# Scores of the self-attention on 32x64 array tiles, probabilities side by side, and a new order of the steps

## The chip, the cores and the metric

The program runs on one core of a Trainium2 chip. The metric is the device time of one execution in microseconds (us). The kernel before takes 731.3 us, the median of three runs (731.15 to 731.71).

## The reference

One decoder block works on x, 128 sequences of 64 tokens with 128 features (8192 tokens), in fp32:

```python
x = layernorm(x + self_attention(x))              # 16 heads of 8, 4 groups of k and v, rope, causal
x = layernorm(x + cross_attention(x, ctx_1024))   # 16 heads of 8, strided mask
x = layernorm(x + moe(x))                         # 4 experts, the best one alone, gelu, 128-512-128
```

In the self-attention q and k pass through two low-rank products each, heads are rotated by position, scores are `q @ k.T * 8**-0.5`, what lies ahead of a token is set to minus infinity, and the softmax over 64 keys weights v. Four query heads share one k and one v.

## The kernel before

The 8192 tokens are 64 tiles of 128, so one tile holds two whole sequences (b = 0, 1). Each engine (TensorE, ScalarE, VectorE, GpSimd, and SyncE for loads) has its own function `step(t, k, i)`, in which the instructions stand in a fixed order written out by hand; there is no planner at run time. In step t an engine does a piece of work for several tiles at once: the projection for tile t, the scores of tile t-1, the probability products of t-2, and so on, up to the scatter of tile t-12. Waits are counts on semaphores, one for each result (`after(eng, S.name, u)` waits for that result of tile u; `after_last` takes the one of several users of a bank that the order puts last). `steps` runs 16 steps unrolled, a loop over blocks of 8, and SKEW (12) further steps in which the pipeline runs empty.

The eight PSUM banks ps0 to ps7 are shared by hand. The self-attention goes like this. The projection of tile t (L394) gives q, k (rotated or to be) and v in ps1. VectorE multiplies by cosines and sines (rc L715, rs L724 and L725). GpSimd adds the two in two instructions of 64 rows each (qkp, L985 and L994), into a padded layout with slots of 32 columns: 8 columns for either sequence, 16 columns that hold a pattern loaded at the start. By this pattern the causal mask comes out of the score product itself. TensorE transposes five blocks (k at L473 into ps4, four of q at L489 into ps7). VectorE adds the two halves of k (kf, L814), GpSimd lays it out four times under a group mask (kfm, L1028), ScalarE copies q back (qT_s, L655, 512 columns). Four products of 128x128 with 256 columns give the scores of 16 heads, two in ps0 (L414, L415) and two in ps1 (L448, L449).

The softmax goes two ways. For ps0 VectorE takes eight maxima over 512 columns (L757) and ScalarE takes eight exponentials with a bias each (L632, L650). For ps1 VectorE takes the maxima (L802) and subtracts them (sm, L832), and ScalarE takes one exponential over 512 columns (L659). Both halves are transposed (L420, L519, four each, both in ps2), copied by ScalarE (pT0 L619, pT1 L663), and multiplied with v: sixteen products with 64 columns on column tiles of 32 (L465), v laid out with a column of ones in vb (four copies, L607). The result is copied (o_s, L645), transposed (L499), divided (L845, L865), and projected (L409, L429).

The cross-attention and the gate follow over the steps t-3 to t-9: queries and keys (L425, L433, L434), the part over five keys (s5, d5, e5, w5), the part over the other direction (Z, pd, PT, U), the output (L399, L400, L439), the norms (x1 L861, x2 L742), the choice of the expert, and the counts (base, L749), by which GpSimd scatters each row to its expert's region in DRAM (L1011). When all rows lie there, the expert stage runs over 19 blocks of 512 rows; its functions are `block_step`, and the change renames its banks only.

At the start SyncE loads the weights, the constants, the two padded buffers qkp (L307), four buffers vb (L309) and four small ones, and then three loads a step: xT of tile t, x of tile t-1, the context of tile t-1 (L319, L323, L327).

Of the kernel before, what the change touches and what calls it, by code (L numbers as in the profile page):

```python
# [15 lines left out]
P = 128  # L16
# [5 lines left out]
G = KVH  # L22
# [11 lines left out]
SKEW = 12  # L34
LEAD = 16
RESIDUAL_LAG = 1
CONTEXT_LAG = 1
# [15 lines left out]
for _name, _w in [("ident", P), ("cos", QKW), ("sin", QKW), ("gmask", G), ("mask5", 5 * H), ("tokmask", 1), ("hmask", H),  # L53
                  ("drow", P), ("dmask", P), ("hdmask", P), ("cmat", P), ("wconst", 4 * H), ("rank", EXPERTS), ("ebase", EXPERTS),
                  ("tri", P), ("ones", P), ("tokid", UNROLL), ("jidx", 32), ("jrow", 32), ("esub", EXPERTS), ("upto", EXPERTS * EXPERTS), ("half", UNROLL), ("idstep", 1),
                  ("qkpad", (R + 1) * P), ("vpad", P)]:
# [14 lines left out]
def constants():  # L71
# [18 lines left out]
    g, s = p // SLOT, p % SLOT  # L90
    put("gmask", ((g[:, None] == np.arange(G)) | (s[:, None] >= 16)).astype(np.float32))
# [27 lines left out]
    qk = np.zeros((P, R + 1, G, SLOT), np.float32)  # L119
    row = 16 * np.arange(G)[:, None] + np.arange(16)[None, :]  # L120
    qk[:, :R, :, 16:] = (pos[:, None, None] == row)[:, None]
    qk[:SEQ, R, :, 16:] = np.where(np.arange(SEQ)[:, None, None] > row, NEG, 0.0)
    put("qkpad", qk.reshape(P, -1))
# [49 lines left out]
def build(nc, x, xT_in, cT_in, consts, wqaT, wqb, wkvaT, wkvb, wsmall, brow, brows, wpack, out):  # L173
# [5 lines left out]
    with ExitStack() as ctx:  # L179
# [6 lines left out]
        def sem(name):  # L186
# [13 lines left out]
        drow16, dmask16 = sb("drow16", [P, P], BF16), sb("dmask16", [P, P], BF16)  # L200

        xT, vb, cT, x1T, prodT, Z = (ring(n, 4, [P, P]) for n in ("xT", "vb", "cT", "x1T", "prodT", "Z"))
        U, cxT, x2T = (ring(n, 4, [P, P]) for n in ("U", "cxT", "x2T"))
        x_in, xb, att, attT, x1p, x1 = (ring(n, 4, [P, E]) for n in ("x_in", "xb", "att", "attT", "x1p", "x1"))
        x1b, V, cs, x2p = (ring(n, 4, [P, E]) for n in ("x1b", "V", "cs", "x2p"))
        rc, rs = (ring(n, 2, [P, QKW]) for n in ("rc", "rs"))
        qkp = ring("qkp", 2, [P, (R + 1) * P])
        qT_s = ring("qT_s", 2, [P, R * P])
        kf = ring("kf", 4, [P, SEQ])  # L210
        kfm = ring("kfm", 2, [P, G * SEQ])
        nmx0, nmx1 = (ring(n, 4, [P, H // 2]) for n in ("nmx0", "nmx1"))
        sm0, pr0, pr1, pT0, pT1 = (ring(n, 2, [P, H * SEQ // 2]) for n in ("sm0", "pr0", "pr1", "pT0", "pT1"))
# [5 lines left out]
        QK, PT = (ring(n, 2, [P, 2 * P]) for n in ("QK", "PT"))  # L219
# [9 lines left out]
        ipos = ring("ipos", 2, [P, 4], I32)  # L229

# [16 lines left out]
        bA, bE, bC, bD = ps0, ps4, ps2, ps5  # L247
        hid = [ps1, ps6, ps7, ps3]

        names = """qkv rc rs vb qkp0 qkp1 kT kf qT qTc kfm s0 max0 sub0  # L250
            exp0 pT0 pTc0 s1 max1 exp1a exp1b pT1 pTc1 pv oc oT rden attn
            attT attTc wout xb x1p st1 mv1 ve1 rstd1 x1 x1b x1T x1Tc q2
            q2c kv kc vc prodT Z sc s5 m5 d5 e5 sum5 r5 w5
            cs sd nm pd rdn PT PTc od U cx cxc wo x2p st2
            mv2 ve2 rstd2 x2 x2T x2Tc gate LG gm ge gr gt oh rank
            pe4 base pj rp ipos id
# [35 lines left out]
        def _(sp):  # L292
# [11 lines left out]
            qlo, qhi = _C["qkpad"]  # L304
# [64 lines left out]
        def _(pe):  # L369
# [16 lines left out]
            pe.wait_ge(S.setup_v, 10)  # L386
            pe.wait_ge(pads_loaded, 160)

            def step(t, k, i):
                u, s = t, k  # L390
                if live(u):
                    after_dma(pe, xT_loaded[s % 4], turn(i, s, 4))
                    after_last(pe, (S.sub0, u - 2), (S.vb, u - 1), (S.sub0, u - 3), (S.vb, u - 2))
                    mm(ps1[:, 0:QKW + G * DH], xT[s % 4][:], wqkv[:], start=True, stop=True).then_inc(S.qkv, 1)  # L394
                u, s = t - 6, k - 6
                if live(u):
                    after(pe, S.cs, u)
                    after(pe, S.U, u)
                    mm(ps3[:, 0:P], U[s % 4][:], PT[s % 2][:, 0:P], start=True, stop=False)  # L399
                    mm(ps3[:, 0:P], cs[s % 4][:], K.ident, start=False, stop=True).then_inc(S.cx, 1)  # L400
                u, s = t - 4, k - 4
                if live(u):
                    after_last(pe, (S.qTc, u + 3), (S.vc, u), (S.x1Tc, u - 1), (S.qTc, u + 2), (S.vc, u - 1), (S.x1Tc, u - 2))
                    after(pe, S.x1, u)
                    tr(ps7[:, 0:P], x1[s % 4][:], K.ident).then_inc(S.x1T, 1)
                u, s = t - 3, k - 3
                if live(u):
                    after(pe, S.attn, u)
                    tr(ps6[:, 0:P], att[s % 4][:], K.ident).then_inc(S.attT, 1)  # L409
                u, s = t - 1, k - 1  # L410
                if live(u):
                    after(pe, S.qTc, u)
                    after(pe, S.kfm, u)
                    mm(ps0[:, 0:256], qT_s[s % 2][:, 256:384], kfm[s % 2][:], start=True, stop=True)  # L414
                    mm(ps0[:, 256:512], qT_s[s % 2][:, 384:512], kfm[s % 2][:], start=True, stop=True).then_inc(S.s1, 1)  # L415
                u, s = t - 2, k - 2
                if live(u):
                    after_last(pe, (S.pTc1, u), (S.LG, u - 6), (S.pTc0, u - 1), (S.pTc1, u - 1), (S.LG, u - 7), (S.pTc0, u - 2))
                    for q in range(4):
                        m = tr(ps2[:, q * P:(q + 1) * P], pr0[s % 2][:, q * P:(q + 1) * P], K.ident)  # L420
                    m.then_inc(S.pT0, 1)
# [679 lines left out]
```

## Time and profile before

| | |
|---|---|
| median of three runs | 731.3 us |
| profiled execution | 731.2 us |
| its span, first to last instruction | 729.2 us |
| busy: TensorE, VectorE, ScalarE, GpSimd | 664.9, 576.5, 522.4, 460.3 us |
| weight loads of TensorE | 540.8 us |
| first projection, start of rc for the last tile, counts complete | 15.22, 492.48, 538.30 us |
| first product of the expert stage | 552.08 us |

The span has two stages: the attention stage up to the counts, which takes nearly three quarters of it, and the expert stage from 552 us on. In the views that follow, PE is TensorE's matmul, PEld its weight load, DVE VectorE, ACT ScalarE, POOL GpSimd, SPq the queue of loads that SyncE issues. Ends of matmuls are modelled, and rows of one engine may overlap at their ends; the distance from one start to the next says more of what a row costs in a row of work.

### The profile page before, as it was taken

The numbers are of one execution on the slowest core, as the hardware profiler recorded it, in microseconds if no ns is written. First come the engines' busy times: TensorE is split into PE (matmuls) and PEld (weight loads), VectorE is DVE, ScalarE is ACT, GpSimd is POOL, SyncE is SP. The second block draws the span as 40 slices with busy tenths as digits, with TensorE's granted clock in tenths as the row PEclk, the third lists the DMA queues.
The fourth block names the chain that finished last, engine by engine and source line by source line (L and its number), as shares of the span: only waits on it lengthen the run. The fifth ranks groups of instructions, "written<-read, shape, count | busy, mean of one in ns | idle before, by whom it ended". The sixth has DMA issues, their size and how long they took to land. (4 is left out here: it accounts for less than half of the span.)

```text
span 729.2 us, 20549 instructions
## 1 busy us (share of the span) xinstructions
PE 664.9 (91%) x6116; PEld 540.8 (74%) x6116; DVE 576.5 (79%) x2432; ACT 522.4 (72%) x1870; POOL 460.3 (63%) x821
## 2 busy tenths in 40 slices
PE   2999999999999999999999999999726999999970
PEld 1789999999999999999999999998513444444430
DVE  1589999999999999999999999999731556655550
ACT  0799999999999999999999999999302433333320
POOL 1355667777777777777777677676650465666563
PEclk9999999999999999999999999999956999999995
DMA  5101011111111110110110110120035444444210
GB/s 184 30 28 31 25 35 38 34 39 35 34 36 33 33 40 29 33 40 29 33 39 29 36 36 29 39 70 8 17 98 164 132 131 121 142 119 135 63 36 11
DMA packets 41228, 41.46 MB, mean 57 GB/s; under 512 B 7181, under 2 KB 32820, under 8 KB 41056
## 3 DMA queue, kind: packets, MB, share of 16 engines
q1 hardware_dynamic: 36704, 32.40, 15.0%
q0 software_dynamic: 4480, 8.53, 3.5%
q8 instruction: 20, 0.33, 0.2%
q14 instruction: 24, 0.20, 0.1%
HBM read 30.49 MB, written 11.20 MB: 57 GB/s over the span
## 5 line engine op out<-in xcount | busy, mean ns | idle before, releaser
L676 ACT ACTIVATE gl<-ps,wr 128x512 f32<-128x512 f32 x76 | 52.1, 687 | 93.4 <-PE ps L541 92.4
L1051 POOL DMA_INDIRECT out<-on,ids x76 | 74.9, 986 | 56.6 <-issue 53.6
L1011 POOL DMA_INDIRECT routed_rows<-x,ipos x64 | 67.7, 1058 | 56.2 <-POOL x L1008 54.0
L541 PE MATMUL ps<-xrT,wr 128*128 128x512 f32 x152 | 74.1, 612 | 0.9 <-DVE xrT L944 0.9
L545 PE MATMUL ps<-gl,wr 128*128 128x512 f32 x152 | 68.4, 593 | 0.0
L632 ACT ACTIVATE pr<-ps,nmx 128x64 f32<-128x64 f32 x256 | 61.2, 348 | 1.4 <-DVE nmx L757 1.4
L650 ACT ACTIVATE pr<-ps,nmx 128x64 f32<-128x64 f32 x256 | 59.8, 324 | 0.0
L985 POOL TENSOR_TENSOR qkp<-rc,rs 64x160 f32<-64x160 f32 x64 | 33.0, 516 | 34.1 <-DVE rs L725 34.1
L1033 POOL TENSOR_TENSOR rstd<-ve,cst 128x1 f32<-128x1 f32 x64 | 36.9, 577 | 27.5 <-DVE ve L853 27.5
L948 DVE TENSOR_SCALAR on<-rr,mv,rstd 128x128 f32<-128x128 f32 x76 | 21.2, 343 | 37.5 <-POOL rstd L1046 37.5
L541 PEld LDWEIGHTS ps<-xrT,wr 128*128 128x128 f32 x152 | 28.4, 197 | 30.2 <-issue 28.3
L545 PEld LDWEIGHTS ps<-gl,wr 128*128 128x128 f32 x152 | 27.5, 190 | 27.7 <-issue 27.7
L607 ACT COPY vb<-ps 64x16 f32<-64x16 f32 x256 | 42.5, 166 | 5.3 <-DVE rs L725 1.5
L1001 POOL TENSOR_TENSOR prodT<-QK 128x128 f32<-128x128 f32 x64 | 30.4, 475 | 24.3 <-ACT QK L615 23.5
L1023 POOL TENSOR_TENSOR rstd<-ve,cst 128x1 f32<-128x1 f32 x64 | 36.7, 573 | 13.4 <-DVE ve L810 13.4
L802 DVE TENSOR_REDUCE nmx<-ps 128x8 f32<-128x512 f32 x64 | 42.2, 660 | 2.5 <-PE ps L449 2.5
L832 DVE TENSOR_TENSOR sm<-ps,nmx 128x512 f32<-128x512 f32 x64 | 43.5, 680 | 0.0
L663 ACT COPY pT<-ps 128x512 f32<-128x512 f32 x64 | 37.6, 587 | 7.8 <-PE ps L519 3.6
L1028 POOL TENSOR_TENSOR kfm<-kf,cst 128x256 f32<-128x256 f32 x64 | 38.8, 606 | 5.5 <-DVE kf L814 5.5
L465 PE MATMUL ps<-pT,vb 128*32 128x64 f32 x2048 | 41.9, 222 | 0.0
L757 DVE TENSOR_REDUCE nmx<-ps 128x8 f32<-128x512 f32 x64 | 40.1, 627 | 2.0 <-PE ps L415 1.9
L659 ACT ACTIVATE pr<-sm 128x512 f32<-128x512 f32 x64 | 40.9, 638 | 0.3 <-DVE sm L832 0.3
(172 smaller groups left out, 2394.7 us busy)
## 6 DMA issues: line engine op xcount, KB each, us to landing
wr<-wpack SPq DMA_DIRECT2D x19, 514.5 KB, 3.5
xr<-routed_rows SPq DMA_DIRECT2D x19, 264.0 KB, 2.8
xT<-xT_in SPq DMA_DIRECT2D x64, 64.0 KB, 1.9
x_in<-x SPq DMA_DIRECT2D x64, 64.0 KB, 1.8
cT<-cT_in SPq DMA_DIRECT2D x64, 64.0 KB
routed_rows<-padrows SPq DMA_DIRECT2D x7, 264.0 KB, 2.3
out<-on,ids POOLq DMA_INDIRECT x76
cst<-consts SPq DMA_DIRECT2D x1, 1129.0 KB, 5.3
```

Of the source, the lines that this page charges most:

```text
L465: m = mm(ps6[SLOT * z:SLOT * (z + 1), (2 * half + bb) * SEQ:(2 * half + bb + 1) * SEQ], vb[s % 4][:, SLOT * (2 * bb + gp):SLOT * (2 * bb + ...
L541: mm(hid[fc][:], hw_[:, fc * P:(fc + 1) * P], xrT[(k - 1) % 2][:], start=True, stop=True).then_inc(S.h_ps, 1)
L545: m = mm([bC, bD][(k - 1) % 2][:], hw_[:, FF + fc * E:FF + (fc + 1) * E], hg[:, fc, :], start=(fc == 0), stop=(fc == FC - 1))
L607: m = cp(vb[s % 4][64 * g2:64 * g2 + 64, bb * 64:(bb + 1) * 64] .rearrange("p (gp z) -> p gp z", gp=2)[:, :, g2 * 16:g2 * 16 + DH], ps1[64 ...
L632: m = nc.scalar.activation(pr1[s % 2][:, h * SEQ:(h + 1) * SEQ], ps0[:, h * SEQ:(h + 1) * SEQ], ACT.Exp, bias=nmx1[s % 4][:, h:h + 1])
L650: m = nc.scalar.activation(pr1[s % 2][:, h * SEQ:(h + 1) * SEQ], ps0[:, h * SEQ:(h + 1) * SEQ], ACT.Exp, bias=nmx1[s % 4][:, h:h + 1])
L659: nc.scalar.activation(pr0[s % 2][:], sm0[s % 2][:], ACT.Exp).then_inc(S.exp0, 1)
L676: nc.scalar.activation(gl[(k - 1) % 2][:, fc, :], hid[fc][:], ACT.Gelu, bias=wr[(k - 1) % 4][:, FF + FC * E + fc:FF + FC * E + fc + 1]).th ...
L802: V.tensor_reduce(nmx0[s % 4][:], ps1[:].rearrange("p (h k) -> p h k", k=SEQ), AX.X, ALU.max, negate=True).then_inc(S.max0, 1)
L832: tt(sm0[s % 2][:].rearrange("p (h k) -> p h k", k=SEQ), ps1[:].rearrange("p (h k) -> p h k", k=SEQ), nmx0[s % 4][:].unsqueeze(2).broadcas ...
L1011: Q.indirect_dma_start(xs, bass.IndirectOffsetOnAxis(ipos[s // 4 % 2][:, (s % 4):(s % 4) + 1], 0), x2[s % 8][:], None, bounds_check=DUMMY ...
L1051: Q.indirect_dma_start(out, bass.IndirectOffsetOnAxis(ids[(k - 2) % 4][:, q:q + 1], 0), on[(k - 2) % 4][:, q, :], None, bounds_check=TOKEN ...
```

## The change

The scores are computed in another layout. q stays in 128 columns (four query heads of a group r, by four groups of 8, by 8 features) and is transposed at once; k (32 columns) is copied four times beside itself by ScalarE (kr) and transposed at once. GpSimd lays the transposed k out under the group mask for both sequences (kx, 512 columns). The causal mask is now written into the bank by a product in bf16 (identity times mask), and the scores are added to it: eight products, each with 32 rows (one r) and 64 columns (one sequence) of the array and 256 columns moving, four r into four banks. Each bank holds 256 columns. VectorE takes four maxima over 256 columns and two subtractions over 256; ScalarE takes eight exponentials with bias for two banks and one over 512 columns for the other two, as before. The two transposed halves of the probabilities lie side by side in one buffer pT, so that one product of the probabilities has 128 columns for both: eight instead of sixteen. VectorE's reduction kf and the padded buffers qkp are gone.

All else is computed as before, but each engine's `step` has a new order, each result has another distance from tile t, and the banks are dealt out anew. The distances, in steps behind t:

| result | before | after |
|---|---|---|
| projection, rope, transposes of q and k | 0 | 0 |
| scores, maxima, exponentials | 1 | 1 (the one over 512 columns: 2) |
| transposes of probabilities, their copies, products | 2 (second half's transposes: 1) | 3 |
| o transposed, att, projection, x1p | 2, 3 | 4 |
| x1; context keys and values; queries, sc, sd | 3; 3; 4 | 5; 5; 6 |
| e5, w5, pd | 5 | 7 |
| PT, od, U, cx, wo, x2p | 5, 6 | 8 |
| x2, its transpose | 7 | 9 |
| gate; rank, counts | 7; 8, 9 | 10; 11 |
| scatter (SKEW) | 12 | 14 |
| loads: x, context | 1, 1 | 0, 3 |

The orders after, in the names of the results:

- TensorE: PT, oT, qkv, gate, q2, pT0, od, pT1, masks, rank, scores, attT, cx, sc, pv, wout, wo, x1T, sd, x2T, qT, kv
- ScalarE: QK of k, PT, e5, V, pd, QK of q, pT0, pT1, vb, ex0, attT, kr, cxT, exp2, o_s, exp3, x1T, x2T, qTk
- VectorE: rden, mv1, rc, LG, att, ve1, sum5, rdn, rs, Z, mv2, U, r5, ve2, x1, maxima 2 1 3, s5, sub1, x2, m5, x1p, x2p, w5, maximum 0, d5, st1, sub0, nm, st2; the routing in between
- GpSimd: rstd1, prodT, qk, rstd2, x1b, xb, scatter, kx, cs

The diff, cut to its core. Removed lines stand in the functions printed above; of the reordered lines, those with the new operations and their waits are shown.

```diff
-SKEW = 12
+SKEW = 14
-RESIDUAL_LAG = 1
-CONTEXT_LAG = 1
+RESIDUAL_LAG = 0
+CONTEXT_LAG = 3
+    put("gmask", (p[:, None] // DH % G == np.arange(G)).astype(np.float32))
+    put("causal", np.where(np.arange(SEQ)[None, :] > pos[:, None], NEG, 0.0))
-        bA, bE, bC, bD = ps0, ps4, ps2, ps5
-        hid = [ps1, ps6, ps7, ps3]
+        bA, bE, bC, bD = ps2, ps4, ps6, ps3
+        hid = [ps1, ps5, ps7, ps0]
-            for i in range(2):
-                sp.dma_start(qkp[i][:], consts[:, qlo:qhi]).then_inc(pads_loaded, 16)
-            for i in range(4):
+            for i in range(8):
                 sp.dma_start(vb[i][:], consts[:, vlo:vhi]).then_inc(pads_loaded, 16)
...
+                u, s = t - 1, k - 1
+                if live(u):
+                    after_last(pe, (S.pd, u - 6), (S.sub1, u - 1), (S.pd, u - 7), (S.sub1, u - 2))
+                    mm(ps0[:, 0:G * SEQ], ident16[:], mask16[:], start=True, stop=False).then_inc(S.mk1, 1)
+                u, s = t - 1, k - 1
+                if live(u):
+                    after_last(pe, (S.attn, u - 3), (S.exp3, u - 1), (S.attn, u - 4), (S.exp3, u - 2))
+                    mm(ps2[:, 0:G * SEQ], ident16[:], mask16[:], start=True, stop=False).then_inc(S.mk3, 1)
...
+                    after(pe, S.kx, u)
+                    for bb in range(2):
+                        for r, bank in enumerate([ps5, ps0, ps6, ps2]):
+                            m = mm(bank[SEQ * bb:SEQ * (bb + 1), 0:G * SEQ], qTk[s % 2][SLOT * r:SLOT * (r + 1), SEQ * bb:SEQ * (bb + 1)],
+                                   kx[s % 2][SLOT * r:SLOT * (r + 1), G * SEQ * bb:G * SEQ * (bb + 1)], start=False, stop=True)
+                    m.then_inc(S.scores, 1)
...
+                                m = mm(ps3[SLOT * z:SLOT * (z + 1), 0:2 * P].rearrange("p (y b q) -> p y b q", y=2, b=2)[:, :, bb],
+                                       vb[s % 8][:, SLOT * (2 * bb + gp):SLOT * (2 * bb + gp + 1)],
+                                       pT[s % 2][:].rearrange("p (y r g b q) -> p y r g b q", y=2, r=R // 2, g=2, b=2)[:, :, r2, gp, bb], start=True, stop=True)
...
+                    after_last(pe, (S.oc, u - 3), (S.pTc0, u - 3), (S.qTc, u - 1), (S.oc, u - 4), (S.pTc0, u - 4), (S.qTc, u - 2))
+                    after(pe, S.kr, u)
+                    tr(ps3[:, 0:P], qk[s % 2][:, 0:P], K.ident)
+                    tr(ps3[:, P:2 * P], kr[s % 4][:], K.ident).then_inc(S.qT, 1)
...
+                u, s = t, k
+                if live(u):
+                    after(act, S.qk, u)
+                    cp(kr[s % 4][:].rearrange("p (r z) -> p r z", r=R), qk[s % 2][:, P:QKW].unsqueeze(1).broadcast_to([P, R, G * DH])).then_inc(S.kr, 1)
...
+                    cp(qTk[s % 2][:], ps3[:, 0:2 * P]).then_inc(S.qTc, 1)
...
+                u, s = t - 1, k - 1
+                if live(u):
+                    after(dve, S.scores, u)
+                    V.tensor_reduce(nmx2[s % 4][:], ps6[:, 0:G * SEQ].rearrange("p (h k) -> p h k", k=SEQ), AX.X, ALU.max, negate=True).then_inc(S.max2, 1)
...
+                    tt(sm0[s % 2][:, 256:512].rearrange("p (h k) -> p h k", k=SEQ), ps0[:, 0:G * SEQ].rearrange("p (h k) -> p h k", k=SEQ),
+                       nmx1[s % 4][:].unsqueeze(2).broadcast_to([P, G, SEQ]), ALU.add).then_inc(S.sub1, 1)
...
+                    after(pool, S.rs, u)
+                    tt(qk[s % 2][:].rearrange("p (m c j) -> p c m j", c=2, j=DH // 2), rc[s % 2][:].rearrange("p (c m j) -> p c m j", c=2, j=DH // 2),
+                       rs[s % 2][:].rearrange("p (c m j) -> p c m j", c=2, j=DH // 2), ALU.add).then_inc(S.qk, 1)
...
+                    after(pool, S.qTc, u)
+                    tt(kx[s % 2][:].rearrange("p (b g k) -> p b g k", b=2, g=G), qTk[s % 2][:, P:2 * P].rearrange("p (b k) -> p b k", b=2).unsqueeze(2).broadcast_to([P, 2, G, SEQ]),
+                       K.gmask.unsqueeze(1).unsqueeze(3).broadcast_to([P, 2, G, SEQ]), ALU.mult).then_inc(S.kx, 1)
```

## Rows read from the trace of the kernel before

**Rows 1.** Windows: stretch, us, then busy us (count) of PE, PEld, DVE, ACT, POOL
```profile
200.00:300.00 100.00, 100.00 (x1141) 92.51 (x1140) 96.36 (x419) 94.29 (x360) 73.02 (x143) 1.00 0.11 34
```

**Rows 2.** Timeline of TensorE over one tile: start, duration, instruction
```profile
299.84 0.60 PE L420 MATMUL ps<-cst,pr 128*128 128x128 f32 x4
...
301.50 0.60 PE L448 MATMUL ps<-kfm,qT_s 128*128 128x256 f32 x2
...
302.37 0.27 PE L454 MATMUL ps<-cst,w 128*128 128x128 f32 x1
...
302.68 0.65 PE L465 MATMUL ps<-pT,vb 128*32 128x64 f32 x32
303.26 0.33 PE L473 MATMUL ps<-cst,qkp 128*128 128x128 f32 x1
...
304.02 0.63 PE L489 MATMUL ps<-cst,qkp 128*128 128x128 f32 x4
304.49 0.39 PE L494 MATMUL ps<-V,PT 128*128 128x128 f32 x2
...
304.93 0.22 PE L504 MATMUL ps<-dmask,drow 128*128 128x128 bf16 x1
304.99 0.44 PE L505 MATMUL ps<-QK,Z 128*128 128x128 f32 x2
...
307.56 0.60 PE L420 MATMUL ps<-cst,pr 128*128 128x128 f32 x4
```

**Rows 3.** Timeline of ScalarE in the same tile
```profile
302.87 0.45 ACT L641 COPY PT<-ps 128x256 f32<-128x256 f32 x1
303.46 0.37 ACT L645 COPY o_s<-ps 128x256 f32<-128x256 f32 x1
303.73 0.93 ACT L650 ACTIVATE pr<-ps,nmx 128x64 f32<-128x64 f32 x4
304.69 0.58 ACT L655 COPY qT_s<-ps 128x512 f32<-128x512 f32 x1
305.17 0.64 ACT L659 ACTIVATE pr<-sm 128x512 f32<-128x512 f32 x1
305.90 0.58 ACT L663 COPY pT<-ps 128x512 f32<-128x512 f32 x1
306.38 0.27 ACT L585 ACTIVATE e<-d 128x80 f32<-128x80 f32 x1
306.68 0.27 ACT L589 COPY cxT<-ps 128x128 f32<-128x128 f32 x1
```

**Rows 4.** Groups by line: busy us, mean ns of one, idle before it
```profile
L832 DVE TENSOR_TENSOR sm<-ps,nmx 128x512 f32<-128x512 f32 x64 | 43.5, 680 | 0.0
L802 DVE TENSOR_REDUCE nmx<-ps 128x8 f32<-128x512 f32 x64 | 42.2, 660 | 2.5 <-PE ps L449 2.5
L742 DVE SCALAR_TENSOR_TENSOR x<-x2p,mv,rstd 128x128 f32<-128x128 f32 x64 | 33.5, 523 | 1.9 <-POOL rstd L1033 1.9
L861 DVE SCALAR_TENSOR_TENSOR x<-x1p,mv,rstd 128x128 f32<-128x128 f32 x64 | 22.1, 345 | 1.0 <-POOL rstd L1023 1.0
L814 DVE TENSOR_REDUCE kf<-ps 128x64 f32<-128x128 f32 x64 | 18.5, 289 | 6.0 <-PE ps L473 2.0
L1028 POOL TENSOR_TENSOR kfm<-kf,cst 128x256 f32<-128x256 f32 x64 | 38.8, 606 | 5.5 <-DVE kf L814 5.5
```

**Rows 5.** Timelines of VectorE and of GpSimd at 299.7 us
```profile
299.70 0.63 DVE L742 SCALAR_TENSOR_TENSOR x<-x2p,mv,rstd 128x128 f32<-128x128 f32 x1
...
299.67 0.51 POOL L985 TENSOR_TENSOR qkp<-rc,rs 64x160 f32<-64x160 f32 x1 [0.27 <-DVE rs L725]
```

**Rows 6.** Timeline of the start, SyncE's queue of loads
```profile
7.74 2.80 SPq L309 DMA_DIRECT2D vb<-consts  x4
```

**Rows 7.** Timeline of VectorE: the last tile enters, its counts are in
```profile
492.48 0.32 DVE L715 TENSOR_TENSOR rc<-ps,cst 128x160 f32<-128x160 f32 x1
...
538.30 0.15 DVE L749 TENSOR_TENSOR base<-ps,base 128x4 f32<-128x4 f32 x1
```

More of the change, by code:

```diff
@@ L406, in step @@
                 u, s = t - 3, k - 3
                 if live(u):
-                    after(pe, S.attn, u)
-                    tr(ps6[:, 0:P], att[s % 4][:], K.ident).then_inc(S.attT, 1)
+                    after_last(pe, (S.qTc, u + 2), (S.oc, u - 1), (S.pTc0, u - 1), (S.qTc, u + 1), (S.oc, u - 2), (S.pTc0, u - 2))
+                    for q in range(4):
+                        m = tr(ps3[:, q * P:(q + 1) * P], pr0[s % 2][:, q * P:(q + 1) * P], K.ident)
+                    m.then_inc(S.pT0, 1)
@@ new lines, in step @@
+                u, s = t - 8, k - 8
+                if live(u):
+                    after(pe, S.PTc, u)
+                    mm(ps4[:, 0:E], PT[s % 2][:, P:2 * P], V[s % 4][:], start=True, stop=True).then_inc(S.od, 1)
+                u, s = t - 3, k - 3
+                if live(u):
+                    after_last(pe, (S.vc, u - 3), (S.x1p, u - 2), (S.attTc, u - 2), (S.pTc1, u - 1), (S.vc, u - 4), (S.x1p, u - 3))
+                    for q in range(4):
+                        m = tr(ps1[:, q * P:(q + 1) * P], pr1[s % 2][:, q * P:(q + 1) * P], K.ident)
+                    m.then_inc(S.pT1, 1)
@@ L410, in step @@
                 u, s = t - 1, k - 1
                 if live(u):
[L412 to L421, printed above, removed]
@@ L481, in step @@
-                u, s = t - 7, k - 7
-                if live(u):
-                    after(pe, S.x2Tc, u)
-                    mm(ps2[:, 0:EXPERTS], x2T[s % 4][:], W.Wg, start=True, stop=True).then_inc(S.gate, 1)
-                u, s = t, k
-                if live(u):
-                    after_last(pe, (S.vc, u - 3), (S.x1Tc, u - 4), (S.qTc, u - 1), (S.vc, u - 4), (S.x1Tc, u - 5), (S.qTc, u - 2))
-                    for r in range(R):
-                        m = tr(ps7[:, r * P:(r + 1) * P], qkp[s % 2][:, r * P:(r + 1) * P], K.ident)
-                    m.then_inc(S.qT, 1)
@@ L491, in step @@
-                u, s = t - 5, k - 5
-                if live(u):
-                    after(pe, S.PTc, u)
-                    mm(ps3[:, 0:E], PT[s % 2][:, P:2 * P], V[s % 4][:], start=True, stop=True).then_inc(S.od, 1)
-                u, s = t - 2, k - 2
-                if live(u):
-                    after(pe, S.oc, u)
-                    for rp in range(R // 2):
-                        m = tr(ps6[:, rp * P:(rp + 1) * P], o_s[s % 2][:, rp * P:(rp + 1) * P], K.ident)
-                    m.then_inc(S.oT, 1)
@@ L624, in step @@
-                u, s = t - 7, k - 7
+                    after(act, S.pv, u)
+                    cp(o_s[s % 2][:], ps3[:, 0:R * SEQ]).then_inc(S.oc, 1)
+                u, s = t - 1, k - 1
+                if live(u):
+                    after(act, S.max3, u)
+                    for h in range(4):
+                        m = nc.scalar.activation(pr1[s % 2][:, 256 + h * SEQ:256+(h + 1) * SEQ], ps2[:, h * SEQ:(h + 1) * SEQ], ACT.Exp, bias=nmx3[s % 4][:, h:h + 1])
+                    m.then_inc(S.exp3, 1)
@@ L646, in step @@
-                u, s = t - 1, k - 1
-                if live(u):
-                    after(act, S.exp1a, u)
-                    for h in range(4, 8):
-                        m = nc.scalar.activation(pr1[s % 2][:, h * SEQ:(h + 1) * SEQ], ps0[:, h * SEQ:(h + 1) * SEQ], ACT.Exp, bias=nmx1[s % 4][:, h:h + 1])
-                    m.then_inc(S.exp1b, 1)
+                    cp(x2T[s % 4][:], ps6[:, 0:P]).then_inc(S.x2Tc, 1)
                 u, s = t, k
```

655 lines of the change are left out of this document (313 added, 342 removed).

## The prediction

> **What bounds the kernel now.** I read the view of busy time in windows first. In a hundred microseconds out of the middle of the attention stage the four engines are nearly full: TensorE 100.00, VectorE 96.36, ScalarE 94.29, GpSimd 73.02 [rows 1]. Three engines within six per cent of each other mean that the busy share alone can't say which one sets the pace, so the second view is TensorE's timeline over one tile. There the reader is to look at the starts, not at the durations (the ends are modelled and overlap): from the four transposes of line 420 at 299.84 to the same line at 307.56 is 7.72 us, and each group starts as soon as the columns of the one before have gone through [rows 2]. For instance two score products of 256 columns fill 301.50 to 302.37, and four transposes fill 304.02 to 304.49. TensorE has no hole in the tile; it sets 7.72 us a tile.
>
> The third view is ScalarE's timeline of the same tile, read for holes. The copy of PT starts at 302.87 and the next one only at 303.46, 0.59 later, while the copy of o_s, which has the same shape, lets the next start after 0.27: 0.32 is waiting. The exponential of line 659 starts at 305.17, is 0.64 long, and the next starts 0.73 later: 0.09 more [rows 3]. So ScalarE needs about 7.72 - 0.41 = 7.31 us a tile and waits for the rest. VectorE is busy for 0.9636 x 7.72 = 7.44 us a tile [rows 1]; its rows overlap a little at their ends, so this is its need from above. The order is then: TensorE 7.72, VectorE at most 7.44, ScalarE 7.31.
>
> **TensorE, step by step.** All per tile, from starts [rows 2].
> Removed: four score products on the whole array, two pairs of 0.87, 1.74 us. Five transposes of qkp: four in 0.47, the fifth of the same shape 0.12, 0.59 us.
> Added: two transposes (q, and k repeated), 2 x 0.12 = 0.24. Four mask products in bf16 with 256 columns: the row of line 504 shows one with 128 columns in 0.06 (304.93 to 304.99), so 0.12 each and 0.48 together; from below 4 x 0.06 = 0.24, from above 0.87, as if they were fp32 passes.
> Added: the eight score products on 32x64 tiles. Each is two passes, and a pass with 256 columns takes 0.87/4 = 0.22 on the whole array. If all eight tiles run at once, two rounds: 0.44. No row of before shows row tiles at work. The nearest one is the probability product of line 465 on column tiles: 32 passes of 64 columns would be 32 x 64/256 x 0.22 = 1.76 us one after another and take 0.58 (302.68 to 303.26), so at least three run at once. Bounds: 0.44 with eight at once, 0.88 with four, 3.5 with none. I take 0.44, plus 0.15 for going into tiled mode and out of it: two transposes ahead of line 465 take 0.31 instead of 0.24, which is 0.07 for one way. Sum 0.59.
> The probability products: sixteen with 64 columns become eight with 128. The columns streamed are the same, so I give them nothing: 0.58 before and after. What they save is weight loads, and those lie beside the passes.
> TensorE after: 7.72 - 1.74 - 0.59 + 0.24 + 0.48 + 0.59 = 6.70 us; with the upper bounds of scores and masks 7.53. It stops being the bound, and the cover that it gave to ScalarE and VectorE is gone: what is late next is one of these two.
>
> The Trainium skill, page "TensorE: Matmul & The Clock Gate", section "Part 3: Packing small matmuls", states that four row tiles together ran 3.07 times as fast as one after another, and row and column tiles together 10.6 times with sixteen tiles. No run here shows row tiles. At 3.07 of 4 the scores would be an estimated 0.57 instead of 0.44 by that page, and TensorE 6.83, still under the other two.
>
> **ScalarE.** The copy of qT shrinks from 512 to 256 columns: from 0.48 (304.69 to 305.17) to the 0.27 of o_s. A new copy lays k out four times (kr, 128x128, SBUF to SBUF): the nearest row is the exponential of line 585, also out of SBUF, 0.30 from start to start; from below half of the 256-column copy, 0.14 [rows 3]. All else is the same set of instructions in another order. 7.31 - 0.21 + 0.30 = 7.40; from below 7.24.
>
> **VectorE.** Two row maxima over 512 columns become four over 256. A maximum over 512 takes 660 ns, a reduction over 128 columns takes 289 [rows 4]; 256 columns are a third of the way between them, 289 + 371/3 = 413, times four is 1.65, which is 0.33 more than two of 660. The subtraction over 512 (680 ns) becomes two over 256: at least 2 x 0.34, so 0 to 0.15 more. The reduction kf (289 ns) goes. Net +0.04 to +0.19 in busy time, of which some overlaps, since short rows follow each other. I take +0.06: 7.44 + 0.06 = 7.50. From below: the update x2 of line 742 takes 523 ns and the same operation with the same shape in line 861 takes 345 [rows 4]; this 0.18 is a collision with GpSimd (below) and can go with the new order, which gives 7.32, and overlapping ends would give up to 0.1 more, 7.2.
>
> **GpSimd** isn't near the bound, 73.02 of 100 [rows 1]. The two half-height sums qkp become one, and kfm (256 columns, 606 ns [rows 4]) becomes kx with 512, about 1.1 us. The scatter DMA stays, one a tile, two steps later in its queue. SP issues the same three loads a tile, the residual one step earlier and the context two steps later; none is waited for today, since TensorE has no hole [rows 2].
>
> **New waits.** Each of the eight accumulators gets other users, so TensorE's mask products wait for the readers of the tile before: pd (ScalarE) on the bank ps0, att (VectorE) on ps2. Behind them on TensorE stand scores, and the maxima on VectorE wait for these. From pd to the exponentials on ScalarE there are some 3 us of ScalarE's own work in its new order (q2, two copies of pT at 0.48, four of vb, an exponential at 0.64, more copies), while mask, scores and one maximum need 0.48 + 0.59 + 0.41 = 1.5. I give these waits nothing; where they bite, it is the rival "new loop".
>
> **The sum.** Pace after: VectorE 7.50 or ScalarE 7.40, both nearly full; I take 7.47. 64 tiles x (7.72 - 7.47) = 16.0 us less.
> Start: SP issues four more loads of vb at 2.80/4 = 0.70 each [rows 6], +2.8, and two of qkp fewer; between 0 and +2.8 I take +1.5.
> End: the last tile enters at 492.48 and its counts are in at 538.30 [rows 7], 45.8 us over nine steps, 5.1 a step. The change lengthens this way to eleven steps: +10 at most; but the tile also passes more light steps at the start, where the pipeline isn't full, which can take back all of it. I take +3.5.
> The expert stage keeps its code; only banks are renamed: 0.
> Sum: -16.0 + 1.5 + 3.5 = -11.0. The profiled execution took 731.2 (span 729.2, 2.0 around it), 0.1 under the median of 731.3: 731.2 - 11.0 = 720.2, say **720**.
>
> **Rivals.**
> *Everything relaxes.* With TensorE at 6.7 nothing holds VectorE back, and it reaches 7.2, as ScalarE does with its lower bound of 7.24: 64 x 0.49 = 31, less 5 for start and end: 705. For it: 0.41 of ScalarE's waiting is waiting for TensorE. Against: two engines at 97% hardly ever run without holes.
> *VectorE meets GpSimd more often* (the slower side). An update of x2 that starts at 299.70 takes 0.63 instead of the 345 ns of its like, and a sum on GpSimd starts at 299.67 and runs for 0.51 [rows 5]: 0.29 for one meeting. VectorE has five such operations a tile (Z, x1, x2, w5, d5), and kx is nearly twice as long as kfm. One meeting a tile more than now makes VectorE 7.50 + 0.29 = 7.79: 64 x 0.07 + 5 = 9.5 slower, 741. It decides from a pace of 7.64 on, where the gain no longer pays for start and end. The Trainium skill, page "GPSIMD Engine Reference", section "Key points", says that the two engines share their SBUF interfaces and that VectorE's instructions with two SBUF inputs contend; the row agrees, with 0.29.
> *Row tiles don't run together* (the change doesn't do what it says). If only the two column tiles run side by side, the scores take 8 x 0.22 = 1.76 + 0.15, TensorE 8.0: 64 x 0.3 + 5 = 24 slower, 755. With none together, 3.5, far over 800. Against: column tiles do run together in [rows 2].
> *A new loop through the banks.* A wait of 0.15 to 0.2 a tile that no engine's work covers makes the pace 7.65, about 731.
>
> **How the numbers follow.** Forecast, pace 7.35 to 7.6, 712 to 728: 0.50. Everything relaxes: 0.17. VectorE and GpSimd: 0.15. Row tiles: 0.10. New loop: 0.08, on both sides of the time of before. A measurement of this kernel tells about 0.2%, 1.5 us, from no change. Faster: 0.50 + 0.17 + 0.04 = 0.71; within 0.2%: 0.06, out of the new loop and the edges of its neighbours; slower: 0.23. The range 704 to 741 leaves out the row tiles and half of the edges at either end.
>
> **What would show it.** Right: in the middle of the stage TensorE's timeline shows holes, the pace is 7.35 to 7.6, ScalarE and VectorE are at 97% or more, the eight score products start within two rounds of 0.22, and the probability products still take some 0.58. Wrong: the score passes start 0.22 apart each; the two-input operations of VectorE are longer than 345 ns beside kx; ScalarE and VectorE both show holes, ended by TensorE's mask products; or the last tile takes over 55 us from entry to counts.

## The result and the profile after

The changed kernel takes 729.72 us (median of 20 runs, 727.9 to 733.57), the kernel before 731.65 beside it (20 runs, 730.93 to 732.2): a ratio of 0.998 with a 95% interval of 0.9971 to 0.9989. That is 1.9 us faster, where 11 were forecast. The profiled execution of the changed kernel took 729.65 us, its span is 727.8. The difference is at the edge of what these measurements can tell from none, so the question is not what the change brought but where the expected gain went.

The first view is the pace, read from one instruction that every tile has once: the product rc, which VectorE does on a tile when it enters. The rows are the entries of tiles 25 and 57, in the timelines of VectorE, 32 tiles apart, first of the kernel before:

```profile
190.24 0.31 DVE L715 TENSOR_TENSOR rc<-ps,cst 128x160 f32<-128x160 f32 x1
...
438.48 0.31 DVE L715 TENSOR_TENSOR rc<-ps,cst 128x160 f32<-128x160 f32 x1
```

and of the changed kernel:

```profile
181.20 0.29 DVE L729 TENSOR_TENSOR rc<-ps,cst 128x160 f32<-128x160 f32 x1
...
427.62 0.29 DVE L729 TENSOR_TENSOR rc<-ps,cst 128x160 f32<-128x160 f32 x1
```

248.24/32 = 7.76 us a tile before, 246.42/32 = 7.70 after: hardly a gain. But the single steps of the changed kernel are not alike. Most take 7.05 to 7.75, 7.38 in the mean, and five of them take 9.98, 9.55, 9.49, 9.97 and 9.49. These five are eight tiles apart, where VectorE's loop over eight steps jumps back to its start. The second view is the timeline at one of the five, VectorE and TensorE together (last in brackets: the idle time ahead of the instruction and what ended it):

```profile
363.83 0.26 DVE L720 RECIPROCAL rden<-ps 128x16 f32<-128x16 f32 x1 [2.25 <-issue]
...
364.25 0.15 DVE L733 TENSOR_TENSOR LG<-ps,bg_b 128x4 f32<-128x4 f32 x1
...
364.46 0.28 PE L426 MATMUL ps<-mask,ident 128*128 128x256 bf16 x1 [1.66 <-DVE LG L733]
```

The reader is to see that VectorE stands still for 2.25 us and waits for no other engine ("issue"), at the first instruction of its loop, and that TensorE's mask product then waits 1.66 us for VectorE. Over the whole run the view of waits has it five times:

```profile
DVE rden L720 <- issue: 9.9, 5, 2.3
```

The page of the changed kernel, its line of the granted clock in 40 slices and its queue of code:

```profile
PEclk9999999999999999999989999999656999999995
...
q14 instruction: 48, 0.39, 0.2%
```

and the same two lines of the kernel before:

```profile
PEclk9999999999999999999999999999956999999995
...
q14 instruction: 24, 0.20, 0.1%
```

Queue 14 moved 48 packets of 0.39/48 MB = 8 KB instead of 24. In the kernel before none of them falls between 183 and 501 us; in the changed one some five come with every turn of the loop. The clock has a dent in the 21st slice, right behind one of the stalls, and it falls earlier at the end. No run below without stalls has such a dent in the middle of the stage; of the runs with stalls some have none either, so it doesn't come with every stall. Three windows (columns as in [rows 1]; after the engines come the granted clock, 1.00 for 2.4 GHz, the DMA share and GB/s):

```profile
200.00:300.00 100.00, 95.22 (x1071) 80.98 (x1070) 96.17 (x456) 94.73 (x386) 73.63 (x133) 1.00 0.12 35
...
366.30:373.20 6.90, 6.90 (x43) 6.39 (x44) 4.82 (x19) 4.66 (x18) 3.54 (x6) 0.51 0.03 11
...
519.90:537.60 17.70, 11.57 (x48) 8.51 (x47) 8.82 (x47) 2.96 (x11) 9.01 (x17) 0.50 0.05 16
```

The first answers to [rows 1]: no engine is at 100 any more. The second follows the stall at 363.8, in which TensorE too had stood idle: for 6.9 us TensorE runs at the lower level (0.51, 1.2 GHz), and that step takes 9.71 us, 2.3 over the mean of 7.38. The third is the end of the attention stage at half clock.

The end itself, in the timeline of all engines: the last tile enters at 478.91, its counts are in at 537.66 (this answers to [rows 7]), and between them is one step of the drain, from one x2p to the next:

```profile
478.91 0.29 DVE L729 TENSOR_TENSOR rc<-ps,cst 128x160 f32<-128x160 f32 x1
...
520.77 0.29 DVE L852 TENSOR_TENSOR x2p<-ps,x1b 128x128 f32<-128x128 f32 x1
520.98 0.29 DVE L855 SCALAR_TENSOR_TENSOR w<-e,cst,r 128x80 f32<-128x80 f32 x1
...
522.05 0.37 ACT L588 COPY PT<-ps 128x256 f32<-128x256 f32 x1 [0.16 <-PE ps L386]
...
522.47 0.80 PE L416 MATMUL ps<-V,PT 128*128 128x128 f32 x2
...
523.72 0.80 PE L464 MATMUL ps<-PT,U 128*128 128x128 f32 x2 [0.33 <-DVE U L781]
...
524.97 0.27 ACT L637 COPY cxT<-ps 128x128 f32<-128x128 f32 x1 [1.91 <-PE ps L465]
...
525.29 0.80 PE L492 MATMUL ps<-wsm,cxT 128*128 128x128 f32 x2 [0.35 <-ACT cxT L637]
...
526.13 0.29 DVE L852 TENSOR_TENSOR x2p<-ps,x1b 128x128 f32<-128x128 f32 x1 [0.92 <-PE ps L492]
...
537.66 0.15 DVE L808 TENSOR_TENSOR base<-ps,base 128x4 f32<-128x4 f32 x1
```

58.75 us from entry to counts, against 45.82 in [rows 7]: 12.9 more. A step of the drain is a chain w, PT, od, U, cx, wo, x2p through one PSUM bank and takes 5.36 us.

The account, by the profiled executions. Pace without the jumps 7.38 instead of 7.76, over 63 steps: 23.9 us less. Light steps at the start (the first entries and the last ones against 63 steps at that pace): 1.9 less. Start of the first tile, 16.31 to 16.09: 0.2 less. Five jumps: 48.48 - 38.72 (the same steps in a run without stalls, below) = 9.8 more, and the step at half clock, less what other steps gain, 2.6 more: 12.4. Entry to counts: 12.9 more. The expert stage with the way to it: 0.8 less; its clock is back at the higher level at 557.5 instead of 559.5, which fits, but no run takes it by itself. Sum: -23.9 - 1.9 - 0.2 + 12.4 + 12.9 - 0.8 = -1.5; the spans differ by 1.4.

### The profile page after: what moved, and what is told of

It is laid out like the page before. It is cut to its first block and busy times, and to the rows that moved or that the text cites. A ratio compares the mean times of both kernels' runs of the same rounds, so it can differ in the third digit from the quotient of the medians.

```text
span 727.8 us, 19447 instructions
## 1 busy us (share of the span) xinstructions
PE 637.2 (88%) x5668; PEld 478.1 (66%) x5668; DVE 559.6 (77%) x2562; ACT 513.5 (71%) x1934; POOL 454.0 (62%) x757
## 5 line engine op out<-in xcount | busy, mean ns | idle before, releaser
L1023 POOL TENSOR_TENSOR kx<-qTk,cst 128x512 f32<-128x512 f32 x64 | 66.6, 1041 | 51.5 <-ACT qTk L665 48.5
L652 ACT ACTIVATE pr<-ps,nmx 128x64 f32<-128x64 f32 x256 | 62.5, 367 | 0.0
L642 ACT ACTIVATE pr<-ps,nmx 128x64 f32<-128x64 f32 x256 | 60.0, 328 | 2.2 <-DVE nmx L812 2.2
L618 ACT COPY vb<-ps 64x16 f32<-64x16 f32 x256 | 42.6, 166 | 14.1 <-DVE rs L764 10.5
L452 PE MATMUL ps<-kx,qTk 32*64 32x256 f32 x1024 | 45.4, 412 | 0.9 <-POOL kx L1023 0.8
L464 PE MATMUL ps<-PT,U 128*128 128x128 f32 x128 | 31.1, 325 | 15.9 <-DVE U L781 15.5
L481 PE MATMUL ps<-pT,vb 128*32 128x128 f32 x1024 | 42.1, 283 | 0.0
L411 PE MATMUL ps<-cst,pr 128*128 128x128 f32 x256 | 38.9, 275 | 1.4 <-ACT qTk L665 1.4
L997 POOL TENSOR_TENSOR qk<-rc,rs 128x160 f32<-128x160 f32 x64 | 34.9, 546 | 8.3 <-DVE rs L764 8.3
L421 PE MATMUL ps<-cst,pr 128*128 128x128 f32 x256 | 38.9, 275 | 0.0
```

The costliest lines, as they stand in the source:

```text
L452: m = mm(bank[SEQ * bb:SEQ * (bb + 1), 0:G * SEQ], qTk[s % 2][SLOT * r:SLOT * (r + 1), SEQ * bb:SEQ * (bb + 1)], kx[s % 2][SLOT * r:SLOT * ...
L481: m = mm(ps3[SLOT * z:SLOT * (z + 1), 0:2 * P].rearrange("p (y b q) -> p y b q", y=2, b=2)[:, :, bb], vb[s % 8][:, SLOT * (2 * bb + gp):SL ...
L618: m = cp(vb[s % 8][64 * g2:64 * g2 + 64, bb * 64:(bb + 1) * 64] .rearrange("p (gp z) -> p gp z", gp=2)[:, :, g2 * 16:g2 * 16 + DH], ps7[64 ...
L642: m = nc.scalar.activation(pr1[s % 2][:, h * SEQ:0+(h + 1) * SEQ], ps6[:, h * SEQ:(h + 1) * SEQ], ACT.Exp, bias=nmx2[s % 4][:, h:h + 1])
L652: m = nc.scalar.activation(pr1[s % 2][:, 256 + h * SEQ:256+(h + 1) * SEQ], ps2[:, h * SEQ:(h + 1) * SEQ], ACT.Exp, bias=nmx3[s % 4][:, h:h ...
L1023: tt(kx[s % 2][:].rearrange("p (b g k) -> p b g k", b=2, g=G), qTk[s % 2][:, P:2 * P].rearrange("p (b k) -> p b k", b=2).unsqueeze(2).broa ...
```

## The experiments

**Is it VectorE's jump?** The theory: at the jump the code of VectorE's loop is loaded anew, and VectorE waits for it. One rival is a wait that comes round every eight tiles, such as the eight-deep rings. In this run all 78 steps of VectorE are written out, so that it has no jump; rings and waits are as they were.

```
-        def steps(eng, step):
+        def steps(eng, step, flat=False):
+            if flat:
+                for t in range(TILES + SKEW):
+                    step(t, t % UNROLL, t // UNROLL)
+                return
...
-            steps(dve, step)
+            steps(dve, step, flat=True)
```

> The changed kernel with VectorE's 78 steps written out one behind the other, so that VectorE has no jump back; every other engine keeps its loop, and no instruction that computes is changed. Theory F (at each of the five jumps back VectorE waits 1.8 to 2.3 us for its code): the five steps of 9.5 to 10 us fall to 7.4, 5 x 2.1 = 10 us are won, and the clock drop behind one of them (2.3 us) may go too; time 717 to 720. Rival W (a wait that comes round with the eight-deep rings of buffers): the five long steps stay, time 729 to 730.

Measured: 717.75 us, ratio to before 0.9808 (0.9788 to 0.9828). The five steps take 7.74 each. Code is loaded here too, one packet every 24.5 us, and costs nothing: it runs ahead of a straight program. The rings are not it.

**Length or place?** VectorE's loop has 311 instructions in the kernel before and 329 in the changed one (counted in the programs). First the loop of before was made longer than the changed one, by three one-element memsets in each step:

```
+                if not isinstance(t, int):
+                    for f in range(3):
+                        V.memset(fill[:, 3 * k + f:3 * k + f + 1], 0.0)
```

> The kernel before with three one-element memsets at the head of each VectorE step inside the loop (24 a turn, 311 instructions become 335; about 0.1 us a tile, and VectorE waits 0.28 us a tile there). Theory F with a limit on the length of the loop body (311 fits, 329 doesn't): stalls of about 2 us of VectorE at the five jumps, of which TensorE's queue of work hides little: 736 to 742, and code loads for each turn in the DMA record. Rival W, or the theory that only the place of the code counts: no stall at the jumps, 731 to 733.

Measured: 731.26 us, 0.9998 (0.9988 to 1.0007), no stall, 24 packets on queue 14. A loop of 335 instructions can do without loading, so length alone is not it. Then the changed kernel's loop was left alone and moved, by 64 one-element memsets ahead of it:

```
+            for f in range(64):
+                V.memset(fill[:, f:f + 1], 0.0)
             steps(dve, step)
```

> The changed kernel with 64 one-element memsets ahead of VectorE's first step (about 2 us of VectorE before the first tile, 4 KB more code in front of the loop; the loop itself unchanged). If the place of the loop's code decides whether it stays loaded: the five stalls go and the time is 720 to 722. Theory F by length, and rival W: the five stalls stay, 729 to 732.

Measured: 717.30 us, 0.9811 (0.9795 to 0.9827), with 23 packets on queue 14. The entries of tiles 25 and 57 in VectorE's timeline:

```profile
179.19 0.29 DVE L730 TENSOR_TENSOR rc<-ps,cst 128x160 f32<-128x160 f32 x1
...
415.28 0.29 DVE L730 TENSOR_TENSOR rc<-ps,cst 128x160 f32<-128x160 f32 x1
```

236.09/32 = 7.38 us: every step is as fast as the undisturbed ones of the changed kernel. Instructions that do nothing made the kernel 12.4 us faster. Two more runs ask what the place is counted in; the first has 128 memsets in the same spot, the second 80 ahead of VectorE's loop in the kernel before.

> The changed kernel with 128 memsets in front of VectorE's loop instead of 64. With the steps written out, one packet of 8 KB (queue 14: 48 packets, 0.39 MB) is loaded every 24.5 us, which is 3.3 steps of some 41 instructions, 137 of them: about 60 bytes each. If what counts is how many 8 KB packets the loop's code is spread over, a shift by 128 instructions puts it back to the same place within a packet: the stalls are there again, jump steps of 9.5 to 10 us, and the time is 728 to 731. If any shift by some dozens of instructions heals it, or the length of the code in front, it stays at 716 to 719.

> The kernel before with 80 memsets in front of VectorE's loop, which does nothing else. Counted in instructions, VectorE's loop begins 35 later in the kernel before than in the changed one, and is 311 long instead of 329. If a loop is loaded anew at each jump when its code is spread over one packet of 8 KB (some 128 instructions) too many, this shift puts the loop of before where that of the changed kernel stands (35 + 80 = 115, near 128), and it gets the stalls that it never had: five steps 1.5 to 2.1 us longer, 738 to 742 us, with some 24 packets more on queue 14. If the place within a packet has nothing to do with it, or the loop of 311 is short enough at any place, 731 to 732.

Measured: with 128 the stalls are back (steps of 9.88, 9.59, 9.61, 9.49, 9.50; 49 packets): 731.65 us, 0.9995 (0.9981 to 1.0009). The kernel before with 80 gets the stalls that it never had: 741.89 us, 1.0144 (1.0127 to 1.0161). Its first instruction of the loop, in the groups by line, and its queue 14 on the page:

```profile
L716 DVE TENSOR_TENSOR rc<-ps,cst 128x160 f32<-128x160 f32 x64 | 20.4, 319 | 15.0 <-issue 10.9 <-PE ps L395 3.8
```

```profile
q14 instruction: 49, 0.40, 0.2%
```

The Trainium skill, page "Runtime: NRT & Kernel Launch", section "Instruction fetch mechanics", says that an engine prefetches its code purely in sequence, in blocks of 16 KiB or 256 instructions, at a cost that is mostly hidden. The same section says that a taken branch to code outside the two blocks at hand makes the engine wait for a fetch. The runs agree with both: in the run with the steps written out the loading costs nothing that can be seen, and at a jump back of these loops it costs some 2 us. They differ on the block, and the measurement decides: the packets have 8 KB, and against blocks of 256 a loop of 329 instructions lies over one block more in only 72 neighbouring places, so that no shift and a shift by 128 could not both be among them.

**What makes the end so long?** One cause was the clock. In this run the drain steps 68 to 71 get three idle bf16 products each behind PT, od, cx and wo, in a bank that is free there, to keep TensorE from pausing:

```
+            def warm(t):
+                if isinstance(t, int) and t >= 68:
+                    for _ in range(3):
+                        mm(ps2[:, 0:G * SEQ], ident16[:], mask16[:], start=True, stop=True)
...
                     tr(ps4[:, P:2 * P], pd[s % 2][:], K.ident).then_inc(S.PT, 1)
+                    warm(t)
```

> The changed kernel with three idle bf16 products of 256 columns behind PT, od, cx and wo in the steps 68 to 71, into a bank that nobody reads any more, so that TensorE has work while it waits. If the halved clock of TensorE makes the steps of the emptying pipeline 5.36 us long: clock at 1.0 there, steps of 4.3 to 4.8, four steps, 2 to 4 us less, 726 to 728. If the chain of eight results from PT to x2p on four engines makes them so long: steps of 5.2 to 5.6 with or without the clock, 729 to 731.

Measured: 726.08 us, 0.9935 (0.9917 to 0.9953); the jumps stall as before. The granted clock stays at the higher level up to 530.4, and the last step of the drain, in VectorE's timeline, takes 4.35 instead of 5.36 us:

```profile
520.80 0.29 DVE L861 TENSOR_TENSOR x2p<-ps,x1b 128x128 f32<-128x128 f32 x1
...
525.15 0.29 DVE L861 TENSOR_TENSOR x2p<-ps,x1b 128x128 f32<-128x128 f32 x1 [0.73 <-PE ps L500]
```

Entry to counts is 55.51 instead of 58.75, so lifting the halved clock gives back 3.2. The kernel before ends at the lower level too, which its window shows (columns as in [rows 1]):

```profile
526.00:538.30 12.30, 6.77 (x26) 4.98 (x26) 5.13 (x26) 1.58 (x7) 6.24 (x11) 0.50 0.05 16
```

What that costs the kernel before was not measured. So the clock has at most 3.2 of the 12.9, and the 9.7 or more that stay fit two more steps of some 5 us. Together with the 64 memsets:

> The changed kernel with the 64 one-element memsets in front of VectorE's loop and the three idle bf16 products behind each of PT, od, cx and wo in the drain steps. If the two gains are independent (the place of the loop's code, the clock in the drain), they add up: 717.3 - 3.6 = 713.7 us, last-tile entry to counts 54 to 55.5 us. Rival: with the stalls gone the clock falls only at 506.5, 17 us ahead of the counts, so that little of the drain is left to gain: 716 to 717.5 us.

Measured: 714.96 us, 0.9765 (0.9749 to 0.9782); entry to counts 55.54. The gains add, less 1.3 us: the end had been 57.27 without the stalls already, so that the clock had less to give.

**Which engine sets the pace now?** Two runs on the kernel with VectorE's steps written out (717.75), each with one more instruction a step that nobody waits for: a memset on VectorE, a copy on ScalarE.

```
+                V.memset(fill[k][:], 0.0)
```

> The changed kernel with VectorE's steps written out and one more instruction a step on VectorE that nobody waits for, a memset of 128x256. It asks whether VectorE has room. If VectorE alone sets the pace, the pace rises by nearly all that the memset takes from its start to the next start (0.15 to 0.3 us by its size): 717.75 + 64 x 0.15 to 0.3 = 727 to 737. If ScalarE sets it, VectorE has 0.1 us or more of room a tile: 718 to 723. If neither is the bound but the round trips among the engines, less than half of it shows.

```
+                cp(fill[k][:], K.ident)
```

> The same with one more 128x128 copy, SBUF to SBUF, a step on ScalarE that nobody waits for, 0.15 to 0.2 us from start to start like kr. If ScalarE sets the pace, it rises by nearly all of it: 717.75 + 64 x 0.15 = 727 to 731. If VectorE alone sets it, 718 to 721. If both are full, about the whole of it shows here and in the run with the memset.

Measured: 724.61 us with the memset (0.9897, 0.988 to 0.9913), 716.82 with the copy (0.9793, 0.9777 to 0.981). From entry to entry over 32 tiles 7.46 and 7.38 us, where the kernel without either has 7.38. ScalarE takes a copy of 0.20 us from start to start without a trace: it has that much room. On VectorE 0.285 us turn into 0.08 a tile and 6.9 us in all. That is less than half, which the expectation had named as the sign that neither engine alone is the bound. A part of the reason is in the groups by line of the run with the memset:

```profile
L774 DVE TENSOR_TENSOR Z<-QK,cst 128x128 f32<-128x128 f32 x64 | 27.8, 435 | 1.0 <-ACT QK L608 0.8
...
L720 DVE MEMSET fill<- 128x256 f32 x78 | 21.2, 272 | 4.0 <-DMA w<-consts 3.7
```

Z takes 435 ns there and 550 without the memset: what VectorE got in addition it partly saved on Z. That leaves about 0.17 us added, of which half reaches the pace. So VectorE has the least room of the two, but isn't shown to set the pace alone. Z's time depends on what runs beside it. This is the timeline of VectorE and GpSimd in the kernel with the 64 memsets, two tiles:

```profile
253.81 0.45 POOL L996 TENSOR_TENSOR prodT<-QK 128x128 f32<-128x128 f32 x1
...
254.00 0.41 DVE L770 TENSOR_TENSOR Z<-QK,cst 128x128 f32<-128x128 f32 x1
...
261.33 1.19 DVE L770 TENSOR_TENSOR Z<-QK,cst 128x128 f32<-128x128 f32 x1
...
261.44 0.44 POOL L996 TENSOR_TENSOR prodT<-QK 128x128 f32<-128x128 f32 x1
261.86 0.51 POOL L1000 TENSOR_TENSOR qk<-rc,rs 128x160 f32<-128x160 f32 x1
```

Z and prodT wait for the same copy and start together. In the second tile Z ends only after prodT and qk have ended, 1.19 us instead of some 0.3. The next run moves Z up in VectorE's order, to where GpSimd does a one-column power:

```
+                u, s = t - 6, k - 6
+                if live(u):
+                    after(dve, S.q2c, u)
+                    tt(Z[s % 4][:].rearrange("p (n h) -> p n h", h=H),
...
                 u, s = t - 8, k - 8
                 if live(u):
                     V.reciprocal(rdn[s % 2][64:P, :], den[s % 4][64:P, :]).then_inc(S.rdn, 1)
...
+                    after_last(dve, (S.st2, u - 9))
                     tt(rs[s % 2][:, hw:QKW], ps7[:, 0:hw], K.sin[:, hw:QKW], ALU.mult).then_inc(S.rs, 1)
-                u, s = t - 6, k - 6
-                if live(u):
-                    after(dve, S.q2c, u)
-                    after_last(dve, (S.st2, u - 3))
-                    tt(Z[s % 4][:].rearrange("p (n h) -> p n h", h=H),
```

(The wait for st2, which Z carried for the instruction behind it, goes to the second product rs.)

> The 64 memsets in front of VectorE's loop, and the product Z moved up in VectorE's order, ahead of the reciprocal rdn, so that it no longer starts beside GpSimd's product prodT. If VectorE alone sets the pace and the meeting of Z and prodT costs it 0.55 - 0.29 = 0.26 us a tile, Z falls to 0.29 to 0.42 us, the pace falls from 7.37 to about 7.2 and the time from 717.3 to 705 to 710. If ScalarE sets the pace as much, Z gets shorter and the pace stays within 0.05 of 7.37: 714 to 718. If the meeting only moves to another instruction, Z gets shorter, another of the two-input operations gets longer by as much, and the pace stays.

Measured: 713.78 us, 0.9748 (0.9731 to 0.9764). In the groups by line Z is short, and no other two-input operation took over its time (x1, the nearest, went from 362 to 382 ns):

```profile
L802 DVE SCALAR_TENSOR_TENSOR x<-x1p,mv,rstd 128x128 f32<-128x128 f32 x64 | 24.4, 382 | 0.6 <-POOL rstd L992 0.6
...
L760 DVE TENSOR_TENSOR Z<-QK,cst 128x128 f32<-128x128 f32 x64 | 19.5, 305 | 9.0 <-ACT QK L605 7.7
```

The pace falls to (410.21 - 178.50)/32 = 7.24: 0.14 a tile from 0.245 that Z gave back. A small part of the rest is a new wait for the copy: of the 7.7 us in the row 0.8 lie between 200 and 300 us, 0.06 a tile. In that stretch TensorE is now busy for 99.92, ScalarE for 97.65 and VectorE for 96.63, so which of them holds the pace there stays open. The entry of the last tile is 5.5 us earlier, but the clock first halves as early as 489 us and the end takes 62.0, so that only 3.5 reach the time. That is short of the 705 to 710 of the theory that VectorE alone is the bound, and the pace falls by more than the 0.05 of the theory that ScalarE sets it as much: neither holds as it was put. The Trainium skill, page "GPSIMD Engine Reference", section "Key points", says that GpSimd shares its SBUF interfaces with VectorE and contends with instructions of two SBUF inputs; the rows agree, at up to 0.9 us a meeting.

All three edits together:

> All three together: 64 memsets in front of VectorE's loop, Z moved up ahead of rdn, and the idle bf16 products in the drain steps 68 to 71. Entry of the last tile as with Z moved alone, 461.1 us; from there to the counts 55.5 us instead of 62.0 if the halved clock makes the difference: 713.8 - 6.4 = 707 us, 705 to 710. Rival: the drain of 62 us comes from Z's new place (the products of the later steps wait for Z's readers) and not from the clock: then 711 to 714.

Measured: 709.20 us (708.22 to 710.93), 0.9697 (0.9676 to 0.9718), entry to counts 56.1: the long end of the run before was the clock, not Z's new place. This version beats both kernels, by 22.2 us and by 20.5.

## Why the prediction was wrong

**TensorE: right in its terms.** It is no longer the bound of the changed kernel and shows holes. Its timeline over the part that the change touches:

```profile
294.09 0.27 PE L430 MATMUL ps<-mask,ident 128*128 128x256 bf16 x1
294.20 0.27 PE L434 MATMUL ps<-mask,ident 128*128 128x256 bf16 x1
...
294.51 0.69 PE L452 MATMUL ps<-kx,qTk 32*64 32x256 f32 x16
295.13 0.33 PE L459 MATMUL ps<-cst,att 128*128 128x128 f32 x1
296.24 0.49 PE L464 MATMUL ps<-PT,U 128*128 128x128 f32 x2 [0.79 <-DVE U L781]
...
297.24 0.65 PE L481 MATMUL ps<-pT,vb 128*32 128x128 f32 x16
297.81 0.49 PE L488 MATMUL ps<-wsm,attT 128*128 128x128 f32 x2
```

A mask product takes 0.11 us (0.12 was forecast), the sixteen score passes 0.62 (0.59), the probability products 0.57 (0.58 before and after). The rival "row tiles don't run together" is out: one after another, sixteen passes would take 16 x 0.22 = 3.5, and 1.76 with only the two column tiles side by side. The sum, 6.70 us a tile, can't be read off as such: TensorE's busy share of 96.85 in the run without stalls (below) contains modelled ends.

**The pace: right in its direction, wrong in VectorE's term.** 7.47 was forecast, 7.38 came, with VectorE the fullest at 97.82 in the run with the 64 memsets, and ScalarE with room:

```profile
200.00:300.00 100.00, 96.85 (x1096) 82.24 (x1095) 97.82 (x466) 96.46 (x390) 76.04 (x137) 1.00 0.13 37
```

The prediction gave VectorE 0.06 us a tile more to do. By busy share times pace it needs 0.9782 x 7.38 = 7.22, against 0.9636 x 7.76 = 7.48 before: 0.26 less. In the groups by line of the changed kernel:

```profile
L769 DVE TENSOR_TENSOR Z<-QK,cst 128x128 f32<-128x128 f32 x64 | 35.2, 551 | 1.4 <-ACT QK L604 1.3
...
L815 DVE TENSOR_REDUCE nmx<-ps 128x4 f32<-128x256 f32 x64 | 26.1, 408 | 0.0
...
L836 DVE SCALAR_TENSOR_TENSOR x<-x2p,mv,rstd 128x128 f32<-128x128 f32 x64 | 21.7, 339 | 2.0 <-POOL rstd L1002 1.9
```

A maximum over 256 columns takes 408 ns where 413 was interpolated from [rows 4]. The update x2 lost its collision, 523 to 339, and Z took one over, 273 in the kernel before to 551. The prediction had given the first as a bound and one more meeting as a rival; both came, and together they make VectorE's rows longer by 94 ns, not shorter. So the 0.26 come from other rows of the new order; which ones, no run shows. The term of the pace was worth 24 us instead of 16.

**The end: the first step that failed.** "The change lengthens this way to eleven steps: +10 at most; but the tile also passes more light steps at the start, ... which can take back all of it. I take +3.5." The light steps took back 1.9 us, not 6.5, and the bound of 10 was none: it priced two steps at the 5.1 of [rows 7], and left out that the drain also runs longer at half clock, which costs up to another 3.2. Measured +12.9 from entry to counts, +11.0 with the light steps. The prediction's own sign for this, over 55 us from entry to counts, was met.

**The start:** +1.5 was taken for four more loads, -0.2 came; they don't delay the first tile.

**The second step that failed: the loop's code was put at nothing.** The jumps and the dent in the clock behind one of them cost 12.4 us. The sum priced VectorE by the busy time of its rows alone, with no term and no reason for what the changed program text costs; but VectorE's loop got another length and place. None of the four rivals named this; "a new loop through the banks" gave 731 by a wait of 0.15 to 0.2 on every tile, and the waits that came are some 2 us on every eighth, with another cause.

Put together, by the profiled executions: -11.0 was forecast and -1.5 came, 9.5 apart. The jumps make 12.4 of it and the end with the light steps 7.5 (11.0 instead of 3.5); the pace takes back 7.9, the start 1.7 and the expert stage 0.8. Without the jumps the measured terms sum to -23.9 - 1.9 - 0.2 + 12.9 - 0.8 = -13.9, and the kernel with the moved loop shows 14.1 (731.4 to 717.3). So the forecast of -11 would have been near for the change in itself, but by luck: the errors in the pace and in the end, nearly 8 us each, go in opposite directions.

## What to carry to other kernels

When a loop of some hundreds of instructions is edited, look in the new trace for idle time that ends in "issue" at the first instruction of the loop, and at the packets of the code queue, before judging the edit: the same loop cost 12 us more or less by where it lay, and 64 instructions ahead of it decided. Price an added pipeline stage at full in the drain, with the clock that the drain really has, and credit the ramp only with what the trace shows it gives. Where two-input operations of VectorE and GpSimd start together, try moving one of them (here Z, 550 to 305 ns), and look where else they meet: the change removed such a meeting at x2 and made one at Z.

## What the runs showed of the hardware

A jump back on VectorE costs either nothing that can be seen or some 2 us (9.9 us of idle time in five jumps), and which of the two changes with a shift by 64 instructions and changes back with 128. A stall of 2.25 us on VectorE, in which TensorE waited 1.66 us, was followed, 2.5 us later, by 6.9 us of TensorE at the lower clock in the middle of a full stage. Eight products on 32x64 tiles, sixteen fp32 passes of 256 columns, take 0.62 us together, the time of three passes on the whole array (0.22 each, [rows 2]).
